# Attention output scaled beside the experts, two blocks of it kept on chip, and a later turn of the closing weights

## The chip, the cores and the metric

The kernel runs on one NeuronCore of a Trainium2 chip. The metric is the device time of one execution in microseconds. The core has TensorE (PE in the profile; PEld is its weight load), VectorE (DVE), ScalarE (ACT), GpSimd (POOL) and SyncE (SP), each with its own instruction queue, and 16 DMA engines that all queues share.

## The reference

Two layers act on x, 4 rows of 1024 tokens of 256 values, everything in fp32:

```
xn = layernorm(x)
s  = attention(xn)                    # 16 heads of 16, causal softmax, then Wout
g  = silu(moe(xn))                    # 8 experts of 256 -> 1024 -> 256, top 2, 640 tokens per expert
x  = x + s * g
xn = layernorm(x)
s  = recurrence(xn @ W_in + b_in) @ C + xn * D     # h[t] = A*h[t-1] + B*u[t],  A = -exp(log_A)
g  = silu(ffn(xn))                    # int32 weights times 1/127, hidden width 768, silu(gate) * up
x  = x + s * g
```

What matters here is s of the first layer. With the softmax written as weights over their sum, the kernel first makes the unnormalised output of each head and the sum of its weights per token, and must multiply one by the reciprocal of the other before the product with Wout.

## The kernel before, in words

Every fp32 product is made of three: operands are split into a high part (a ScalarE cast to fp32r) and a low part (a VectorE subtraction), and `split_product` (lines 107 to 109) multiplies high by high, high by low and low by high. So each matrix and each activation passes a cast and a subtraction before TensorE may use it.

The program has four stages, one block each, with all engines meeting between them. At the start of each, GpSimd adds a constant to each of that stage's semaphores (`prime`, line 64), and an engine's first wait passes when its own is primed.

1. `build_project`: layer norm, q, k, v, router.
2. `build_attend`: scores, exponentials, values. Per unit of four heads ScalarE copies the result to `outT`, and SyncE stores 16 rows per head to `attn_t` and one row of weight sums to `weight_sums` in DRAM (lines 790 and 792). SyncE ends the stage with waits on these stores (`out_kept`).
3. `build_experts`: for each expert, `gate_up` makes 16 steps (8 chunks of the hidden width by two halves of the queue). A step is twelve products on TensorE (`gps`, `ups`), Silu on ScalarE (`act_out`), `hidden` on VectorE, the cast `hhi` on ScalarE, the subtraction `hlo` on VectorE. TensorE may start step n once `hidden` of step n-2 is there. Then `down` makes five row tiles; ScalarE copies each to one of two `rows` buffers and SyncE stores it. Meanwhile the next expert's weights come in and are split. SyncE's order in an expert is: the next queue, three weight loads, five stores. In expert 0 the weight sums are turned into reciprocals on VectorE and stored to `shares_t`.
   In the last expert SyncE loads the closing stage's integer weights and three square matrices instead (`load_next`), GpSimd multiplies the integers by 1/127 (line 1192), and TensorE turns them in 18 groups of two blocks (`turn_next`, line 1202) between the steps of `gate_up`: `beside(n)` gives the groups that stand behind step n. ScalarE casts a turned group and VectorE subtracts (both `split<-tps`). Two buffers `tps` are used in turn: group n waits for `next_lo` of group n-2.
4. `build_finish`: first the attention output is projected in eight blocks of 512 tokens, then a loop over eight blocks does the rest. For each block of the projection, SyncE loads `attn_t` (512 KB) and, by two broadcasts, the shares (2 x 256 KB); GpSimd multiplies them in place (`scale_attn`, line 1581); ScalarE casts (`attn_hi`, line 1684); VectorE subtracts (`attn_lo`, line 1768); TensorE makes 24 products (`project`); ScalarE keeps them (line 1688). The load of block n waits for `attn_lo` of block n-2, as there are two buffers (they are the recurrence's `state`). GpSimd's queue also holds the gathers of the expert answers (line 1561, eight indirect DMAs for each block), and VectorE's queue holds `mix(0)`, which needs the first gather, between `attn_lo` of blocks 1 and 2. Four blocks on stand `add_first`, the statistics and `fxn` of block 0. Only when all eight blocks are kept does TensorE turn `fxn` (line 1620) and the loop begins.

The last part of the loop is the same in both kernels.

## Time and profile before

| | |
|---|---|
| median of three timed runs | 1414.5 us (1412.37 to 1417.4) |
| the profiled execution's own time, its span | 1413.8 us, 1412.0 us |
| TensorE busy, instructions | 1234.5 us (87%), 8011 |
| VectorE, ScalarE, GpSimd busy | 995.5, 699.1, 358.9 us |
| projection ahead of the closing loop | 1063 to 1144 us from the span's start |
| last expert's gate and up products | 1001.5 to 1046 us |

### The profile page before, as it was taken

To read this page: it belongs to the slowest core of one execution; us is meant where nothing else is said; L and a number is where in the kernel's file an instruction comes from. 1 tells how busy PE (TensorE), PEld (TensorE's weight loads), DVE (VectorE), ACT (ScalarE), POOL (GpSimd) and SP (SyncE) were. 2 spreads that over 40 slices of the span, in tenths; PEclk is the share of its full clock that TensorE was granted. 3 is DMA by queue.
4 is the path that set the end of the run, shared out by engine and by line. 5 is a ranking of instruction groups with operands and counts; after the bars stand their busy time and mean duration, and the time that the engine had idled before them with its cause. 6 is when DMAs were issued, how large, how long until landed. Compare 5 with 4: busy or idle time off the path is not lost. (4 is left out here: it accounts for less than half of the span.)

```text
span 1412.0 us, 22937 instructions
## 1 busy us (share of the span) xinstructions
PE 1234.5 (87%) x8011; PEld 871.7 (62%) x8011; DVE 995.5 (71%) x2544; ACT 699.1 (50%) x1462; POOL 358.9 (25%) x386
## 2 busy tenths in 40 slices
PE   6777557999999999998699999999792579999998
PEld 5666312333333333332599999999792568888887
DVE  7799877999999999881356455564451368888873
ACT  3355303777877777878345445554341323333332
POOL 1066370122112112685000000000304444444110
PEclk7599856999999999999799999999896789999999
DMA  8068797445654664512403333133305612222100
GB/s 293 2 159 177 150 167 149 66 63 80 89 79 64 91 93 63 92 54 65 150 24 119 120 127 112 41 111 120 108 12 163 180 42 61 60 68 71 42 15 31
DMA packets 107316, 133.27 MB, mean 94 GB/s; under 512 B 30580, under 2 KB 77366, under 8 KB 107200
## 3 DMA queue, kind: packets, MB, share of 16 engines
q1 hardware_dynamic: 100576, 117.36, 36.4%
q0 software_dynamic: 6144, 13.65, 3.7%
q10 hardware_dynamic: 480, 0.79, 0.4%
q8 instruction: 64, 1.05, 0.3%
q14 instruction: 52, 0.43, 0.1%
HBM read 89.53 MB, written 44.96 MB: 95 GB/s over the span
## 5 line engine op out<-in xcount | busy, mean ns | idle before, releaser
L955 ACT ACTIVATE probs<-scoreT 128x512 f32<-128x512 f32 (+3 forms) x768 | 326.3, 496 | 116.3 <-PE scoreT L912 111.0
L874 PE MATMUL score<-kst,qst 96*128 96x512 bf16 (+3 forms) x768 | 252.3, 345 | 28.7 <-DMA vst<-v_rows 22.6
L980 DVE CUSTOM_DVE_ANT_0 score<-score,queue 128x512 f32<-128x512 f32 (+3 forms) x512 | 246.3, 507 | 42.5 <-PE score L874 36.1
L912 PE MATMUL scoreT<-qst,kst 99*128 99x512 bf16 (+3 forms) x768 | 239.1, 333 | 11.2 <-issue 6.9
L912 PEld LDWEIGHTS scoreT<-qst,kst 99*128 99x128 bf16 x768 | 73.3, 98 | 195.9 <-ACT probs L955 139.7
L984 DVE TENSOR_REDUCE rowmax<-score 128x1 f32<-128x512 f32 x256 | 175.6, 686 | 7.7 <-PE score L874 7.6
L893 PE MATMUL outps<-probs,vst 128*17 128x512 f32 (+3 forms) x1536 | 162.0, 494 | 4.3 <-POOL probs L840 2.8
L840 POOL TENSOR_SCALAR_AFFINE_SELECT probs<-probs 128x512 f32<-128x512 f32 x128 | 81.7, 638 | 320.5 <-ACT probs L955 320.4
L874 PEld LDWEIGHTS score<-kst,qst 96*128 96x128 bf16 x768 | 75.9, 99 | 90.3 <-DMA vst<-v_rows 23.1
L1286 ACT CAST hhi<-hidden 128x320 fp32r<-128x320 f32 x128 | 59.0, 461 | 125.4 <-DVE hidden L1341 125.4
L1345 DVE TENSOR_TENSOR hlo<-hidden,hhi 128x320 fp32r<-128x320 f32 x128 | 65.2, 509 | 76.4 <-ACT hhi L1286 76.4
L1341 DVE TENSOR_TENSOR hidden<-act_out,ups 128x320 f32<-128x320 f32 x128 | 62.4, 487 | 63.6 <-ACT act_out L1282 40.3
L107 PE MATMUL yps<-split,fhhi 128*128 128x256 f32 x224 | 66.7, 298 | 39.7 <-DVE fhlo L1768 37.5
L1192 POOL TENSOR_SCALAR fresh<-fresh 128x1536 f32<-128x1536 int32 x2 | 8.2, 4094 | 332.2 <-DMA fresh<-in_L_attn_Wout 332.2
L980 DVE DVE_READ_ACCUMULATOR2_ANT rowmax<- 128x1 f32 x512 | 72.7, 142 | 0.0
L1713 ACT CAST fhhi<-fhidden 128x512 fp32r<-128x512 f32 x48 | 29.8, 621 | 86.3 <-DVE fhidden L1845 86.3
L107 PEld LDWEIGHTS yps<-split,fhhi 128*128 128x128 f32 x224 | 45.8, 204 | 41.4 <-DVE fhlo L1768 38.4
L1561 POOL DMA_INDIRECT answer<-answers,index x64 | 64.1, 1002 | 23.5 <-issue 17.1
L820 POOL DMA_INDIRECT queues<-xn_all,slots x64 | 63.0, 984 | 15.7 <-issue 13.6
L108 PE MATMUL yps<-split,fhlo 128*128 128x256 f32 x224 | 65.9, 294 | 0.0
L109 PE MATMUL yps<-split,fhhi 128*128 128x256 f32 x224 | 65.8, 294 | 0.0
L893 PEld LDWEIGHTS outps<-probs,vst 128*17 128x17 f32 x1536 | 25.9, 95 | 64.4 <-ACT probs L955 49.6
(279 smaller groups left out, 3207.7 us busy)
## 6 DMA issues: line engine op xcount, KB each, us to landing
qk_parts<-parts SPq DMA_DIRECT2D x32, 384.0 KB, 2.8
qst<-qk_parts SPq DMA_DIRECT2D x96, 128.0 KB, 7.3
kst<-qk_parts SPq DMA_DIRECT2D x90, 128.0 KB, 7.9
fresh<-in_L_ffn_wg SPq DMA_DIRECT2D x8, 1024.0 KB, 7.3
fresh<-in_L_ffn_wu SPq DMA_DIRECT2D x8, 1024.0 KB, 9.5
raw<-in_L_ffn_wd SPq DMA_DIRECT2D x8, 1024.0 KB, 11.5
queues<-zeros SPq DMA_DIRECT2D x10, 512.0 KB, 7.5
queue<-queues SPq DMA_DIRECT2D x8, 640.0 KB, 4.8
```

The source lines that it names most:

```text
L107: nc.tensor.matmul(out, left[0], right[0], start=first, stop=False)
L108: nc.tensor.matmul(out, left[1], right[0], start=False, stop=False)
L109: return nc.tensor.matmul(out, left[0], right[1], start=False, stop=last)
L840: nc.gpsimd.affine_select(out=tile, in_=tile, compare_op=ALU.is_ge, fill=0.0, base=0, pattern=[[0, 4], [1, P]], channel_multiplier=-1).the ...
L874: nc.tensor.matmul(bank[:, 0:width], qst[q][0:STACK, h, qt * P:(qt + 1) * P], kst[q][0:STACK, h, k0:k0 + width], start=True, stop=True).th ...
L893: mm = nc.tensor.matmul(outps[32 * h:32 * h + VW, off:BANK], vst[q][:, j, h * VW:(h + 1) * VW], probs[s % 3][:, h, off:BANK], start=j == 0 ...
L912: nc.tensor.matmul(scoreT[m % NTURNED][:, off:BANK], kst[q][:, h, j * P:(j + 1) * P], qst[q][:, h, qc * BANK + off:(qc + 1) * BANK], start ...
L955: nc.scalar.activation(probs[s % 3][:, h, off:BANK], scoreT[m % NTURNED][:, off:BANK], ACT.Exp).then_inc(exp_done, 1)
L980: nc.vector.tensor_tensor_reduce(out=bank, in0=bank, in1=causal[:, BANK - width:BANK], scale=1.0, scalar=-3e38, op0=ALU.add, op1=ALU.max, ...
L984: nc.vector.tensor_reduce(top, bank, AX.X, ALU.max).then_inc(max_done, 1)
L1345: nc.vector.tensor_tensor(hlo[:, f, cols], hidden[n % 2][:, :], hhi[:, f, cols].bitcast(F32), ALU.subtract).then_inc(hlo_done, 1)
L1561: nc.gpsimd.indirect_dma_start(answer[k][s][:, t, :], None, g.answers, bass.IndirectOffsetOnAxis(ap=index[s][:, k, t:t + 1], axis=0)).then ...
```

## The change

Five things, in the order of the program.

1. SyncE no longer ends the attention stage with the waits for `out_kept`. It waits for them in the expert stage, behind the load of `wd` and ahead of that of the sums.
2. In each expert e the attention output of one block is scaled: SyncE loads the block and its shares behind the next expert's weights (`load_attn(e)`), GpSimd multiplies, and in the next expert SyncE stores the result back to `attn_t` (`keep_attn`). Expert 0 does so after a wait for the store of the reciprocals. The order is blocks 2 to 7, then 0 and 1.
3. Blocks 0 and 1 are not stored: they stay in the two `state` buffers, which are now allocated outside both stages.
4. The 18 turns of the last expert stand behind steps 5 to 15 instead of 0 to 15. GpSimd's eighth multiplication stands behind the scaling of the integers.
5. The closing stage begins with x, the vectors and `dmat`; it loads six blocks without shares, and GpSimd begins with the gathers.

```diff
@@ build_attend
-        out_kept = [sem(f"out_kept{n}") for n in range(2)]
+        out_kept = g.out_kept
@@ sync
                 slots(sp, slot)
-                for qc in range(2):
-                    sp.wait_ge(out_kept[qc], PRIME + KEPT * B * QUADS)
                 sp.wait_ge(first_queue_in, 16)
@@ build_experts
+NEXT_STEPS = 11
+SCALE_ORDER = [2, 3, 4, 5, 6, 7, 0, 1]
         def beside(n):
-            return range(len(groups) * n // GU, len(groups) * (n + 1) // GU)
+            n -= GU - NEXT_STEPS
+            return range(len(groups) * n // NEXT_STEPS, len(groups) * (n + 1) // NEXT_STEPS) if n >= 0 else range(0)
@@ sync
+                def load_attn(j):
+                    if j >= 2:
+                        sp.wait_ge(attn_out[j % 2], PRIME + 16 * (j // 2))
+                    sp.dma_start(g.state[j % 2][:, :, :], g.attn_t[:, tokens(j)].rearrange("(c p) t -> p c t", p=P)).then_inc(attn_in[j % 2], 16)
+                    for c in range(KC):
+                        heads = g.shares[c * P // DH:(c + 1) * P // DH, tokens(j)]
+                        sp.dma_start(shares[j % 2][:, c, :], heads.unsqueeze(1).broadcast_to([P // DH, DH, CHUNK])).then_inc(attn_in[j % 2], 16)
+
+                def keep_attn(j):
+                    sp.wait_ge(attn_scaled, PRIME + j + 1)
+                    sp.dma_start(g.attn_t[:, tokens(j)].rearrange("(c p) t -> p c t", p=P), g.state[j % 2][:, :, :]).then_inc(attn_out[j % 2], 16)
                     if more:
                         load_queue(e + 1)
                         load_weights(e + 1)
+                    if not more:
+                        load_next()
                     if e == 0:
                         sp.wait_ge(sums_turned, PRIME + 1)
                         sp.dma_start(g.shares.rearrange("h (a t) -> (h a) t", a=P // H), sums[:, :]).then_inc(sums_out, 16)
-                    if not more:
-                        load_next()
+                        sp.wait_ge(sums_out, PRIME + 16)
+                    if e >= 1 and e - 1 < 2 * B - 2:
+                        keep_attn(e - 1)
+                    load_attn(e)
                     for t in range(CT):
                         store(e, t, (s + t) % 2)
...
+                    for qc in range(2):
+                        sp.wait_ge(g.out_kept[qc], KEPT * B * QUADS)
                     sp.dma_start(sums[:, :], g.weight_sums.rearrange("h (a t) -> (h a) t", a=P // H)).then_inc(sums_in, 16)
@@ gpsimd
+                def scale_attn(j):
+                    pool.wait_ge(attn_in[j % 2], PRIME + 16 * (1 + KC) * (j // 2 + 1))
+                    nc.gpsimd.tensor_tensor(g.state[j % 2][:, :, :], g.state[j % 2][:, :, :], shares[j % 2][:, :, :],
+                                            ALU.mult).then_inc(attn_scaled, 1)
+                for j in range(2 * B - 1):
+                    scale_attn(j)
                 for m in range(MATS):
...
+                scale_attn(2 * B - 1)
@@ build_finish, sync
                 def first():
-                    load_attn(0, 0)
-                    load_attn(1, 1)
                     load_x(0, 0)
@@ gpsimd
                 def first():
-                    scale_attn(0, 0, 0)
                     gather(0, 0, 0)
-                    scale_attn(1, 1, 0)
-                    scale_attn(2, 0, 1)
                     nc.gpsimd.memset(rstd_power[:, :], -0.5).then_inc(power_set, 1)
                     pool.wait_ge(power_set, PRIME + 1)
-                    scale_attn(3, 1, 1)
                     gather(1, 1, 0)
-                    for n in range(B, 2 * B):
-                        scale_attn(n, n % 2, n // 2)
@@ scalar
                 def attn_hi(n, s):
-                    act.wait_ge(attn_scaled, PRIME + n + 1)
+                    if n >= 2:
+                        act.wait_ge(attn_in[s], PRIME + 16 * (n // 2))
```

What this does to the order of instructions is seen at three places. The first is ScalarE in the last expert, from its first step; `act_out` is the Silu, `hhi` the cast of a step, and `split<-tps` the cast of a turned group. Before:

```order
L1282 ACTIVATE act_out<-gps 128x320
L1286 CAST hhi<-hidden 128x320
L1292 CAST split<-tps 128x256
L1282 ACTIVATE act_out<-gps 128x320
L1286 CAST hhi<-hidden 128x320
```

After, in its steps 4 to 6:

```order
L1318 ACTIVATE act_out<-gps 128x320
L1322 CAST hhi<-hidden 128x320
L1318 ACTIVATE act_out<-gps 128x320
L1322 CAST hhi<-hidden 128x320
L1328 CAST split<-tps 128x256
L1318 ACTIVATE act_out<-gps 128x320
L1322 CAST hhi<-hidden 128x320
L1328 CAST split<-tps 128x256 x2
```

Steps 0 to 4 have no turned group, and from step 5 on the numbers are 1, 2, 1, 2, 2, 1, 2, 2, 1, 2, 2.

The second is GpSimd from the expert stage to the start of the closing stage; `fresh` and `raw` hold the integers, `state` an attention block. Before:

```order
L1192 TENSOR_SCALAR fresh<-fresh 128x1536 x2
L1192 TENSOR_SCALAR raw<-raw 128x1536
L1132 UNCONDITIONAL_BRANCH
L1547 UNCONDITIONAL_BRANCH
L1581 TENSOR_TENSOR state<-state,shares 128x1024
L1556 COPY index<-slots 128x8
L1561 DMA answer<-answers,index 128x256 x8
L1581 TENSOR_TENSOR state<-state,shares 128x1024 x2
L1588 MEMSET rstd_power 128x4
```

After:

```order
L1220 TENSOR_TENSOR state<-state,shares 128x1024 x7
L1227 TENSOR_SCALAR fresh<-fresh 128x1536 x2
L1227 TENSOR_SCALAR raw<-raw 128x1536
L1220 TENSOR_TENSOR state<-state,shares 128x1024
L1138 UNCONDITIONAL_BRANCH
L1576 UNCONDITIONAL_BRANCH
L1585 COPY index<-slots 128x8
L1590 DMA answer<-answers,index 128x256 x8
L1610 MEMSET rstd_power 128x4
```

All eight multiplications have moved ahead of the end of the expert stage, and the first gather stands first behind it.

The third is SyncE at the start of the closing stage. Before:

```order
L1513 DMA state<-attn_t 128x2x512
L1516 DMA shares<-shares_t 128x1x512 x2
L1513 DMA state<-attn_t 128x2x512
L1516 DMA shares<-shares_t 128x1x512 x2
L1520 DMA fresh<-in_L_attn_x 128x4x256
L1535 DMA vecs<-in_L_attn_b_in 128x2x1
L1535 DMA vecs<-in_L_attn_B_vec 128x2x1
L1535 DMA vecs<-in_L_attn_log_A 128x2x1
L1537 DMA dmat<-in_L_attn_D 128x256
```

After:

```order
L1551 DMA fresh<-in_L_attn_x 128x4x256
L1564 DMA vecs<-in_L_attn_b_in 128x2x1
L1564 DMA vecs<-in_L_attn_B_vec 128x2x1
L1564 DMA vecs<-in_L_attn_log_A 128x2x1
L1566 DMA dmat<-in_L_attn_D 128x256
L1551 DMA fresh<-in_L_attn_x 128x4x256
L1547 DMA state<-attn_t 128x2x512 x6
```

Six DMAs ahead of the vectors are gone, and the loads of a block are one DMA instead of three.

## Rows read from the trace of the kernel before

**Rows 1.** Stretches: length, busy us (instructions) of each engine, granted clock, DMA share, GB/s.

```profile
960.00:1002.50 42.50, 42.50 (x316) 42.50 (x316) 24.08 (x40) 20.99 (x44) 0.00 (x0) 1.00 0.29 103
1002.50:1018.00 15.50, 6.33 (x34) 6.06 (x33) 2.27 (x5) 2.65 (x7) 9.53 (x3) 0.67 0.66 212
1063.00:1145.00 82.00, 36.63 (x198) 34.92 (x199) 27.82 (x46) 19.67 (x20) 43.10 (x33) 0.67 0.53 151
1145.00:1412.00 267.00, 255.49 (x1500) 223.18 (x1498) 205.29 (x357) 87.06 (x128) 77.66 (x65) 0.99 0.18 50
```

**Rows 2.** Chain of waits, closing stage: start, us, what.

```profile
1065.62 8.00 DMA shares<-shares_t
...
1093.95 5.72 DMA shares<-shares_t
```

**Rows 3.** Attention to experts: SyncE's longest wait there, its first issue, TensorE's first turn.

```profile
SPq L810 <- DMA weight_sums<-outT: 0.9, 1, 0.9
...
682.30 0.40 SPq L1171 DMA_DIRECT2D raw<-in_L_ffn_wd  x1
...
684.97 1.11 PE L1210 MATMUL tps<-ident,queue 128*128 128x128 f32 x4 [8.14 <-POOLq L1185]
```

**Rows 4.** Expert 1: products, issue of its stores, and landing times of loads.

```profile
741.50:769.60 28.10, 28.10 (x197) 28.10 (x196) 15.50 (x32) 12.82 (x33) 0.00 (x0) 1.00 0.41 138
...
771.86 12.47 SPq L1148 DMA_DIRECT2D answers<-rows  x5
...
raw<-in_L_ffn_wd SPq DMA_DIRECT2D x8, 1024.0 KB, 11.5
...
queue<-queues SPq DMA_DIRECT2D x8, 640.0 KB, 4.8
```

**Rows 5.** Last expert: the stretch, GpSimd's scalings, TensorE's wait, one long `hlo`.

```profile
1001.50:1046.30 44.80, 34.76 (x231) 33.68 (x230) 22.08 (x47) 17.46 (x48) 12.24 (x3) 0.89 0.23 74
...
1008.47 8.18 POOL L1192 TENSOR_SCALAR fresh<-fresh 128x1536 f32<-128x1536 int32 x2 [332.20 <-DMA fresh<-in_L_attn_Wout]
1016.63 4.08 POOL L1192 TENSOR_SCALAR raw<-raw 128x1536 f32<-128x1536 int32 x1
...
1012.64 0.69 PE L1202 MATMUL tps<-ident,fresh 128*128 128x128 f32 x2 [9.17 <-POOL fresh L1192]
1013.66 0.47 PE L109 MATMUL gps<-qlo,whi 128*128 128x320 f32 x1
...
1017.62 2.57 DVE L1345 TENSOR_TENSOR hlo<-hidden,hhi 128x320 fp32r<-128x320 f32 x1 [0.60 <-ACT hhi L1286]
```

**Rows 6.** Last expert: ScalarE's `hhi` casts ahead of and behind the two-turn step.

```profile
1030.03 0.46 ACT L1286 CAST hhi<-hidden 128x320 fp32r<-128x320 f32 x1 [0.74 <-DVE hidden L1341]
...
1032.54 0.46 ACT L1286 CAST hhi<-hidden 128x320 fp32r<-128x320 f32 x1 [1.02 <-DVE hidden L1341]
```

**Rows 7.** GpSimd: multiplication (ns min/median/max), priming, one slow issue, gathers' landing.

```profile
L1581 POOL TENSOR_TENSOR state<-state,shares x8: 2338/2356/2862, 1073.7 to 1131.8; 128x1024 f32<-128x1024 f32 x8
...
L64 POOLq EVENT_SEMAPHORE  x141: 17/17/17, 2.4 to 1066.7; - x141
...
1082.14 1.95 POOL L1561 DMA_INDIRECT answer<-answers,index  x1 [0.30 <-issue]
...
answer<-answers,index POOLq DMA_INDIRECT x19, 4.4
```

**Rows 8.** Closing stage, the steps of the walk: decay, first product, two `fhlo`, first turn.

```profile
1080.81 0.20 ACT L1736 ACTIVATE decay<-vecs 128x2 f32<-128x2 f32 x1 [16.17 <-DMA dmat<-in_L_attn_D]
...
1083.33 0.58 PE L107 MATMUL yps<-split,fhhi 128*128 128x256 f32 x1 [22.57 <-DVE fhlo L1768]
...
1098.02 1.22 DVE L1768 TENSOR_TENSOR fhlo<-state,fhhi 128x1024 fp32r<-128x1024 f32 x1
...
1116.37 2.27 DVE L1768 TENSOR_TENSOR fhlo<-state,fhhi 128x1024 fp32r<-128x1024 f32 x1 [11.84 <-ACT fhhi L1684]
...
1144.29 0.88 PE L1620 MATMUL ftps<-ident,fxn 128*128 128x128 f32 x6 [1.10 <-ACT projected L1688]
```

More of the change, by code:

```diff
@@ L676 @@
 EARLY = 20
+KEPT = 16 * 2 * 4
 def build_attend(nc, g, wg, wu):
@@ L1102, in build_experts @@
         next_lo = sem("next_lo")
+        shares = [sb(f"shares{n}", [P, KC, CHUNK]) for n in range(2)]
         sums_in = sem("sums_in")
+        attn_in = [sem(f"eattn_in{n}") for n in range(2)]
+        attn_scaled = sem("eattn_scaled")
+        attn_out = [sem(f"eattn_out{n}") for n in range(2)]
         sums_turned = sem("sums_turned")
@@ L1424, in build_finish @@
         drive = sb("drive", [P, KC, CHUNK])
-        state = two("state", [P, KC, CHUNK])
+        state = g.state
         shi, slo = sb("shi", [P, KC, CHUNK], F32R), sb("slo", [P, KC, CHUNK], F32R)
@@ L1435, in build_finish @@
         attn = state
-        shares = two("shares", [P, KC, CHUNK])
         ahi, alo = [[part[:, s * KC:(s + 1) * KC, :] for s in range(2)] for part in (hhi, hlo)]
@@ L1451, in build_finish @@
         gate1_done = sem("gate1_done")
-        attn_scaled = sem("attn_scaled")
         ahi_done = sem("ahi_done")
@@ L1925, in build @@
         g.slots = ctx.enter_context(nc.sbuf_tensor("slots", [P, TOPK, NT], U32))
+        g.out_kept = [ctx.enter_context(nc.semaphore(f"out_kept{n}")) for n in range(2)]
         build_constants(nc, ctx, g)
```

25 lines of the change are left out of this document (11 added, 14 removed).

## The prediction

> **What bounds the kernel now.** I read the stretches first [rows 1]. Inside an expert (960 to 1002.5) TensorE is busy for all of its 42.5 us at the full clock, so nothing done on GpSimd or SyncE there can save time; it can only cost. Two stretches are different. Between 1002.5 and 1018 TensorE works 6.3 of 15.5 us: it stands at the first turn of the closing stage's weights until GpSimd has scaled them. And between 1063 and 1145, where the attention output is projected before the closing loop starts, it works 36.6 of 82 us, at a mean clock of 0.67. After 1145 it is busy for 255 of 267 us again. The chain of waits says who holds these 82 us [rows 2]: loads of `shares`, then GpSimd's multiplication, with the index gathers on the same queue between them. The change takes both out of this stretch, so the gain is to be looked for there; what comes after follows as a block.
>
> The sum is made against the profiled execution's own 1413.8 us (span 1412.0); the median of the three timed runs, 1414.5, is 0.7 above it.
>
> **A. Attention to experts: -0.5 us.** SyncE closed the attention stage with a wait for the last stores, 0.9 us [rows 3]; now it stands ahead of the load of `sums`, which is not needed before 725. Against that GpSimd primes five more semaphores ahead of the one that releases TensorE's first turn. Priming some 30 takes from 682.3 to 684.97, 0.09 each, so +0.4.
>
> **B. Scaling beside the experts: +2.4 us.** Per expert SyncE gets up to four more DMAs (keep 0.5 MB, load 0.5 MB, two broadcasts of 0.25 MB) behind the weights of the next expert and ahead of its five stores. In expert 1 the weights are issued from 741, the last lands 11.5 us after its issue, about 754 [rows 4]; in the closing stage 1 MB of attention and shares landed 5.7 to 8.0 us after the last of its issues, which take 1.6 themselves [rows 2]; so the 1.5 MB land by about 764, and the first store of that expert is issued at 771.9. That is eight microseconds of cover, and beyond it the two row buffers give 2.9 us each before TensorE waits. In expert 0 the stores also stand behind the round trip of `sums` (725.8 + 0.3 + 2.1) and three issues, some 1.6: first store at 730 instead of 726.2. Its buffer is wanted for the third tile at 734.0, so nothing.
>
> GpSimd's eight multiplications of 2.36 us [rows 7] are not free, though. VectorE's `hlo` subtraction reads two tiles of SBUF; it takes 0.49 us, but the one that met a GpSimd operation took 2.57: started at 1017.62, 1 us into the third scaling [rows 5]. Likewise `fhlo` took 2.27 instead of 1.22 under a multiplication [rows 8]. Meanwhile `hidden` and `split`, with one input in PSUM, kept their 0.49 and 0.42. So a multiplication inside the gate and up products delays one `hlo` by up to 2.36. What can TensorE take? A step lasts 1.76 (16 steps in the 28.1 us from 741.5) [rows 4]. `hidden` ends 0.7 after its product and TensorE needs it 1.76 after; 0.2 more lies between `hlo` and the next `hidden`: slack about 1.3. Delays lie between 1.1 and 2.36 (an operation that meets a running `hlo` waits for it first), so the loss is 0 to 1.1, mean 0.4. The multiplications of experts 1 to 6 start near 762, inside the products, and that of expert 0 falls in its down product, where VectorE is done: 6 x 0.4 = 2.4, bounds 0 and 6.6.
>
> The Trainium skill (page "SBUF — State Buffer", section "Who interferes with whom") has the same as a rule, and it speaks against this change: VectorE instructions with two SBUF inputs and GpSimd instructions that read SBUF exclude each other for a whole instruction. The trace agrees on who is held, yet the 2.57 us `hlo` ended 0.5 us before the 4.08 us scaling did, so it was let in after 3.1 us of it. Held for the whole of it, as the page has it, C below would be some 2 us dearer and the sum an estimated 1383.6.
>
> **C. Last expert: -2.6 us.** Its gate and up products run from 1001.5 to 1046.1, 44.6 us: 16 steps of 1.76 (28.2), 18 turns of 0.21 (3.8), the wait of 9.17 and then twelve products at the 1.2 GHz level (each recorded at 0.47 instead of 0.31, together 1.4 us more), the rest small [rows 5, 6]. Now no turn stands in steps 0 to 4 and 18 stand in the last 11: seven steps have two, four have one. Were that all, it would be 5 x 1.76, 0.5 of waiting (first turn due at 1012.1, weights scaled at 1012.6), 7 x 2.5 and 4 x 1.95 (the one two-turn step inside the row took 2.51, its neighbours 1.98): 34.6 us, 10.0 saved. But in the kernel before, TensorE's wait had emptied VectorE during the first two scalings; only the third met an `hlo`. Now all three (1008.5 to 1020.7, unmoved, because the integers' load is issued at the same point) meet working steps. I walk it with the 3.1 us hold: `hlo` 3 is due at 1009.9, gets in at 1011.7; `hlo` 4 due 1013.3, gets in 1015.8; `hlo` 5 due 1017.4, gets in 1019.9, and its `lo` for the first turn ends at 1020.7. TensorE's third turn needs that buffer: it stands from 1015.2 to 1020.8. After such a pause it runs at the lower level, as it did after 9.17 us [rows 5]: step 7 takes 3.2 us and ends at 1024.3, about when the eighth multiplication (1021 to 1023.3) lets go. Eight steps remain, six with two turns: 15 + 3.9, end at 1043.6. That is 42.0 instead of 44.6. Bounds: -10.0 (nobody held) and +1.0 (two-turn steps at 3.0).
>
> **D. Start of the closing stage: -31.5 us.** All from its start at 1063.3 in the old time.
> - Before, the three vectors and `dmat` stood behind 2.5 MB and landed at 1080.8; that released the first `ahi` cast (`fhhi` in the rows) and the first product at 1083.33 [rows 8]. Now only one 0.5 MB load is ahead. Five issues of about 0.6 from 1064.5, landing 4.5 later like the 640 KB of a queue [rows 4]: decay at about 1072 (bounds 1070 and 1075). Blocks 0 and 1 lie in `state`. First product at 1074.5; its 24 products take 5.1 us at the lower level and 2.8 at 2.4 GHz.
> - GpSimd's first work is now the gather. It primes until 1066.7, then index and eight issues 1.25 apart: 1067.8 to 1077.6, with about 1 us more for each `fhlo` beneath it (one issue under a `fhlo` took 1.95 instead of 0.95 [rows 7]): 1079. Landing 4.4 after the issue, at the median: 1081.5. `mix` of block 0 stands in VectorE's queue ahead of `fhlo` 2 and waits for that. It is the new late one: 1081.5 + 3.2 of mixing + 1.2 gives `fhlo` 2 done at 1085.9; it was 1099.2. Bounds 1083 and 1088.
> - From there six blocks use two buffers: `fhlo` n done, SyncE wakes and issues (0.8), 0.5 MB instead of 1 MB lands. 640 KB landed in 4.8 [rows 4], so 4.5; then cast 1.04 and `fhlo` 1.22: 7.6 per two blocks. On ScalarE the first gate (1.28 + 1.06) and on VectorE `add_first`, the statistics and `fxn` (2.4, 2.0, 2.2) stand between them as before. Walking it, `fhlo` 3 ends 1087.1, 4 at 1093.3, 5 at 1100.4, 6 at 1103.5, 7 at 1107.8; the product of block 7 (4.6 before, partly at the lower level) and the copy 1.0 end at 1113. The turn of `fxn` began at 1144.29. Saved 31.5; bounds 26 (loads as slow as before's 7.3) and 36 (products at full clock, gather landing early).
>
> The Trainium skill, same section, holds that descriptor writing needs GpSimd's write side, which a two-input subtraction does not take. The 1.95 us issue speaks against it here; by the rule the gather would be through 2 us sooner.
>
> **Sum:** -0.5 + 2.4 - 2.6 - 31.5 = -32.2; 1413.8 - 32.2 = 1381.6 us.
>
> **The rivals.**
> - *GpSimd holds nobody up for long* (SBUF operations slip between each other, or the scalings land where VectorE has slack): B is 0, C is -10.0. For it: only one long `hlo` is on record, and TensorE lost just 0.5 us to it. Against: two tiles show it. 1413.8 - 0.5 - 10.0 - 31.5 = 1371.8. Chance 0.20.
> - *The projection keeps a wait of its own*: 1 MB of gathers shares the DMA engines with the attention loads, each load takes 7.3 again (2.5 rounds of 2.8, 7 us) and `mix` starts 4 later. D is -20.5: 1392.6. For it: the DMA share of 0.53 over the stretch, twice that of the experts [rows 1]. Against: of what was moved there 5 MB of 12.5 go. Chance 0.17.
> - *The stores stand behind the new transfers*: SyncE issues in order; if keep, load and broadcasts of an expert were not through when its second row is ready, ScalarE and then TensorE would wait in every expert. It decides from 1.5 MB taking over 25 us (753 to 772, and two buffers of 2.9); at 31 us each of seven experts loses 6: 1381.6 + 42 = 1423.6, slower than before. Against: 11 us at the rates of [rows 2]. Chance 0.03.
>
> Forecast 0.60, own range 1374 to 1389. With the first two rivals the range is 1367 to 1393. All cases but the last are faster by far more than 0.3% (4.2 us), which is about what a measurement can tell here: faster 0.96, same 0.01, slower 0.03.
>
> **What would show it.** Right: the first product of the closing stage some 20 - 9 = 11 us behind its start instead of 20; VectorE idle before `answer`, released by the gather; the turn of `fxn` about 50 us behind the start instead of 81; three `hlo` of 2 to 3.5 us around 1009 to 1021 and TensorE waiting for VectorE's `split` there, not for GpSimd; one `hlo` over 1 us in each of experts 1 to 6. Wrong: `hlo` at 0.49 everywhere (first rival), waits of ScalarE's `fhhi` for `attn_t` loads of over 6 us (second), waits of `rows` for `answers` (third). If the stretch up to the turn shrinks by under 20 us, D's walk is wrong as a whole.

## The result, and the profile after

The changed kernel takes 1391.7 us (median of 4 runs, 1387.4 to 1393.7) against 1414.9 for the kernel before, timed beside it: a ratio of 0.983, 95% interval 0.980 to 0.986. It is faster by 1.7%. That is 10 us slower than forecast: inside the wide range (1367 to 1393, which counts the rivals), but 2.7 us outside the forecast's own (1374 to 1389). So a good part of this section is about where the ten went. The profiled execution took 1391.8 us, its span is 1389.8.

The same stretches as in [rows 1], from the kernel after (length, busy us and instructions of PE, PEld, DVE, ACT, POOL, granted clock, DMA share, GB/s): the seventh expert, the first 15.5 us of the last one, all of its gate and up products, the projection from the start of the closing stage to the turn of `fxn`, the rest.

```profile
963.00:1005.00 42.00, 41.86 (x307) 41.59 (x306) 25.31 (x40) 21.16 (x45) 2.41 (x1) 1.00 0.41 141
1008.50:1024.00 15.50, 12.19 (x83) 11.68 (x81) 10.32 (x12) 5.21 (x14) 8.86 (x3) 1.00 0.81 277
1007.50:1049.50 42.00, 35.37 (x231) 33.75 (x230) 28.98 (x47) 17.43 (x48) 14.57 (x4) 0.92 0.31 104
1066.60:1122.00 55.40, 32.01 (x192) 30.99 (x192) 24.17 (x46) 19.38 (x20) 26.30 (x26) 0.75 0.48 133
1122.80:1389.80 267.00, 255.43 (x1500) 223.31 (x1497) 205.28 (x357) 87.01 (x128) 75.54 (x63) 0.99 0.18 48
```

At the start of the last expert TensorE works 12.2 of 15.5 us instead of 6.3, but over all of its products it is still idle for 6.6 of 42 us. The projection is shorter, with the mean clock at 0.75 instead of 0.67, but TensorE is still idle for 23 of its 55 us. By stage:

| stage | before | after | change | forecast |
|---|---|---|---|---|
| up to the last values product of attention (untouched) | 676.4 | 678.6 | +2.2 | 0 |
| from there to the first turn of the experts (A) | 8.56 | 8.47 | -0.1 | -0.5 |
| first gate product of expert 0 to that of expert 7 (B) | 311.5 | 315.4 | +3.9 | +2.4 |
| gate and up products of the last expert (C) | 44.6 | 41.8 | -2.8 | -2.6 |
| its down product | 17.2 | 17.2 | 0 | 0 |
| closing stage up to the turn of `fxn` (D) | 80.9 | 55.4 | -25.5 | -31.5 |
| from there to the end | 267.7 | 267.8 | 0 | 0 |
| span | 1412.0 | 1389.8 | -22.2 | -32.2 |

Left out are the 5.0 us from the first turn to the first gate product of expert 0, alike in both.

**B.** The multiplications of experts 1 to 6 stand inside the gate and up products, and each of them kept one `hlo`. GpSimd's timeline after (start, us, engine, line, tiles, idle before and releaser):

```profile
738.87 2.37 POOL L1220 TENSOR_TENSOR state<-state,shares 128x1024 f32<-128x1024 f32 x1 [60.38 <-DMA shares<-shares_t]
762.64 2.42 POOL L1220 TENSOR_TENSOR state<-state,shares 128x1024 f32<-128x1024 f32 x1 [21.39 <-DMA shares<-shares_t]
...
852.56 2.41 POOL L1220 TENSOR_TENSOR state<-state,shares 128x1024 f32<-128x1024 f32 x1 [43.99 <-DMA shares<-shares_t]
```

VectorE's `hlo` of experts 1 to 6 in one row (count; ns min/median/max), one of the long ones, and the one wait of ScalarE's copies to `rows` for a store (of 32 waits; us, times), with its row:

```profile
L1381 DVE TENSOR_TENSOR hlo<-hidden,hhi x96: 491/493/2587, 745.7 to 993.5; 128x320 fp32r<-128x320 f32 x96
...
L1381 DVE TENSOR_TENSOR hlo<-hidden,hhi x1: 2510/2510/2510, 852.8 to 852.8; 128x320 fp32r<-128x320 f32 x1
...
  DMA answers<-rows: 5.4, 1
...
739.24 0.37 ACT L1342 COPY rows<-dps 128x256 f32<-128x256 f32 x1 [5.38 <-DMA answers<-rows]
```

The longest `hlo` of experts 1 to 6 were 2.06, 1.50, 2.51, 2.08, 2.59 and 2.04 us, and the experts lost 0.44, 0, 0.88, 0.44, 0.96 and 0.41 us against 43.6 each: 3.1 together. In each the loss is what the `hlo` took above its own 0.49, less some 1.1 us; that is the slack of the chain (the prediction had 1.3).

The rest is in the down product of expert 0, which is 0.9 us longer from its first row copy to its last (16.7 instead of 15.8). The third row copy waited 5.38 us for a store that stood on SyncE's queue behind the attention load and landed 7.6 us after its issue, where the median of these five is 1.8. That wait had been costed at nothing. The 0.9 is a net figure. TensorE waits 1.97 us in this down product in both kernels, for a `qlo` that stands behind VectorE's reciprocals. In the 5 us behind that wait the granted clock was 0.66 in the kernel before, and 1.00 in this run. The experiments show both levels with and without the store's wait, and that the clock makes 1.5 us of difference: the store cost 2.4 here, and the clock gave back 1.5. Here is TensorE's first work behind the wait in the kernel after, then those 5 us before and after (the granted clock is third from the end):

```profile
728.04 0.44 PE L1246 MATMUL tps<-ident,queue 128*128 128x128 f32 x2 [1.97 <-DVE qlo L1367]
```

```profile
726.08:731.08 5.00, 5.00 (x30) 5.00 (x31) 4.88 (x4) 2.32 (x3) 0.00 (x0) 0.66 0.24 82
728.04:733.04 5.00, 5.00 (x42) 5.00 (x43) 5.00 (x5) 3.83 (x5) 0.00 (x0) 1.00 0.54 166
```

**C.** VectorE, then TensorE, then GpSimd in the last expert after, to be read against [rows 5]:

```profile
1015.92 2.80 DVE L1381 TENSOR_TENSOR hlo<-hidden,hhi 128x320 fp32r<-128x320 f32 x1 [0.59 <-ACT hhi L1322]
...
1019.71 3.07 DVE L1381 TENSOR_TENSOR hlo<-hidden,hhi 128x320 fp32r<-128x320 f32 x1 [0.59 <-ACT hhi L1322]
...
1023.77 3.06 DVE L1381 TENSOR_TENSOR hlo<-hidden,hhi 128x320 fp32r<-128x320 f32 x1 [0.59 <-ACT hhi L1322]
...
1028.16 1.90 DVE L1381 TENSOR_TENSOR hlo<-hidden,hhi 128x320 fp32r<-128x320 f32 x1 [0.59 <-ACT hhi L1322]
...
1027.32 0.66 PE L1238 MATMUL tps<-ident,fresh 128*128 128x128 f32 x2 [5.60 <-DVE split L1387]
...
1015.14 8.17 POOL L1227 TENSOR_SCALAR fresh<-fresh 128x1536 f32<-128x1536 int32 x2 [27.48 <-DMA fresh<-in_L_attn_Wout]
1023.29 4.07 POOL L1227 TENSOR_SCALAR raw<-raw 128x1536 f32<-128x1536 int32 x1
1027.35 2.36 POOL L1220 TENSOR_TENSOR state<-state,shares 128x1024 f32<-128x1024 f32 x1
```

Each of the three scalings and the eighth multiplication keeps one `hlo`, and TensorE stands 5.6 us for VectorE's `split`, as long as the walk had it. The first `hlo` ends at 1018.72, while the first scaling runs until about 1019.2: again let in 3.1 us into a scaling of 4.08.

**D.** ScalarE, TensorE, VectorE and GpSimd in the projection after, with its start (the table load) first. The rows that answer are [rows 7, 8].

```profile
1066.61 1.28 ACT L1756 ACT_TABLE_LOAD   x1 [2.19 <-PEq L1138]
1074.38 0.20 ACT L1756 ACTIVATE decay<-vecs 128x2 f32<-128x2 f32 x1 [6.49 <-DMA dmat<-in_L_attn_D]
...
1096.47 1.01 ACT L1708 COPY projected<-yps 128x1024 f32<-128x1024 f32 x1 [9.04 <-PE yps L109]
1097.38 1.05 ACT L1704 CAST fhhi<-state 128x1024 fp32r<-128x1024 f32 x1
...
1111.14 1.01 ACT L1708 COPY projected<-up_bank 128x1024 f32<-128x1024 f32 x1 [5.63 <-PE up_bank L109]
1112.06 1.05 ACT L1704 CAST fhhi<-state 128x1024 fp32r<-128x1024 f32 x1
...
1076.90 0.58 PE L107 MATMUL yps<-split,fhhi 128*128 128x256 f32 x1 [12.89 <-DVE fhlo L1788]
1090.95 0.58 PE L107 MATMUL yps<-split,fhhi 128*128 128x256 f32 x1 [5.51 <-DVE fhlo L1788]
...
1080.47 0.95 POOL L1590 DMA_INDIRECT answer<-answers,index  x1 [0.30 <-issue]
...
1086.47 1.20 DVE L1778 TENSOR_SCALAR answer<-answer,share 128x256 f32<-128x256 f32 x4 [8.41 <-DMA answer<-answers,index]
...
1112.82 2.37 POOL L1599 TENSOR_TENSOR side<-fxn,dmat 128x1024 f32<-128x1024 f32 x1 [2.30 <-DVE fxn L1835]
...
1113.14 3.13 DVE L1788 TENSOR_TENSOR fhlo<-state,fhhi 128x1024 fp32r<-128x1024 f32 x1 [0.41 <-ACT fhhi L1704]
```

What the reader is to see: VectorE stood 8.41 us in front of `mix`, with `fhlo` 2 behind it in its queue; TensorE stood too and ran the next product on the lower level (granted clock 0.50 from 1090.95 to 1096.05; its first matmul is recorded at 0.58 us, where later ones are 0.38); ScalarE's copy of that product waited 9.04 us, with the cast of block 4 behind it. The last `fhlo` then met GpSimd's `side`.

### The profile page after: what moved, and what is told of

The parts are those of the page before. It is cut to its first block and busy times, and to the rows that moved or that the text cites. A ratio compares the mean times of both kernels' runs of the same rounds, so it can differ in the third digit from the quotient of the medians.

```text
span 1389.8 us, 22947 instructions
## 1 busy us (share of the span) xinstructions
PE 1234.7 (89%) x8011; PEld 870.6 (63%) x8011; DVE 1006.8 (72%) x2544; ACT 698.2 (50%) x1462; POOL 359.7 (26%) x386
## 5 line engine op out<-in xcount | busy, mean ns | idle before, releaser
L910 PE MATMUL scoreT<-qst,kst 99*128 99x512 bf16 (+3 forms) x768 | 238.9, 333 | 12.2 <-issue 7.9
L1381 DVE TENSOR_TENSOR hlo<-hidden,hhi 128x320 fp32r<-128x320 f32 x128 | 81.7, 638 | 76.3 <-ACT hhi L1322 76.3
L1377 DVE TENSOR_TENSOR hidden<-act_out,ups 128x320 f32<-128x320 f32 x128 | 62.2, 486 | 56.6 <-ACT act_out L1318 34.6
L1220 POOL TENSOR_TENSOR state<-state,shares 128x1024 f32<-128x1024 f32 x8 | 19.2, 2399 | 292.3 <-DMA shares<-shares_t 292.3
L818 POOL DMA_INDIRECT queues<-xn_all,slots x64 | 62.9, 983 | 15.7 <-issue 14.1
```

The costliest lines, as they stand in the source:

```text
L910: nc.tensor.matmul(scoreT[m % NTURNED][:, off:BANK], kst[q][:, h, j * P:(j + 1) * P], qst[q][:, h, qc * BANK + off:(qc + 1) * BANK], start ...
L1381: nc.vector.tensor_tensor(hlo[:, f, cols], hidden[n % 2][:, :], hhi[:, f, cols].bitcast(F32), ALU.subtract).then_inc(hlo_done, 1)
```

## The experiments

Each kernel was timed with the kernel before beside it: after_again, pieces, nomul and mixlate against 1417.7 us; steps16, nokeep, actscale and combo against 1415.2; steps16p, combo_again and combo_warm against 1416.8. Edits are against the changed kernel, with the main lines shown.

**The changed kernel once more.** No edit.

> The changed kernel once more, as the yardstick for the others. All theories: seven experts (first gate product of expert 0 to that of expert 7) 315.4 us, last gate and up products 41.8, start of the closing stage to the turn of fxn 55.4, each within 0.5; the loss in expert 0 (its third row copy waits 5.4 us for a store) comes again, since it is an order in SyncE's queue and not chance.

Measured: 1387.3 us, ratio 0.979 (0.976 to 0.982); span 1385.9. Closing stage 56.1 and last expert 41.5 as in the first run, but experts 0 to 6 took 312.3 instead of 315.4. ScalarE's row copy waited 4.43 us for a store again, yet expert 0 took no longer than in the kernel before (down product 15.7 us instead of 15.8); the longest `hlo` of experts 1 to 6 was 1.96 us, and they lost 0.9 us instead of 3.1. So the held `hlo` cost by where in a 1.76 us step the multiplication happens to begin, and two profiled runs of one kernel differ by 2.2 us for it. Half of the expectation seemed to fall: the wait is there each time, the loss against the kernel before is not. But the clock behind TensorE's 1.97 us wait was 1.00 here too, and a down product at that level without a store's wait takes 14.3 us (combo), so the store cost 1.4 us in this run as well, hidden by the clock.

**GpSimd's operations in pieces of 512 columns.**

```diff
-                    nc.gpsimd.tensor_tensor(g.state[j % 2][:, :, :], g.state[j % 2][:, :, :], shares[j % 2][:, :, :],
-                                            ALU.mult).then_inc(attn_scaled, 1)
+                    for c in range(KC):
+                        nc.gpsimd.tensor_tensor(g.state[j % 2][:, c, :], g.state[j % 2][:, c, :], shares[j % 2][:, c, :],
+                                                ALU.mult).then_inc(attn_scaled, 1)
...
-                    nc.gpsimd.tensor_scalar(raw[m][:, 0:WHOLE], raw[m][:, 0:WHOLE].bitcast(I32), SCALE, None,
-                                            ALU.mult).then_inc(scaled_done, 1)
+                    for p in range(0, WHOLE, BANK):
+                        nc.gpsimd.tensor_scalar(raw[m][:, p:p + BANK], raw[m][:, p:p + BANK].bitcast(I32), SCALE, None,
+                                                ALU.mult).then_inc(scaled_done, 1)
```

The waits on `attn_scaled` and `scaled_done` count the pieces.

> GpSimd's integer scaling is cut into nine operations of 512 columns (about 1.4 us each) instead of three of 1536, its multiplications into halves of 512 (about 1.2 us each). Theory (a GpSimd operation that reads SBUF holds VectorE's two-input subtraction until that operation is through, and lets it in between two operations): no hlo over 2 us, each hold under the slack of 1.3; last gate and up products from 41.8 to 36 to 38 us, seven experts from 315.4 to 312.5. Rival 1 (GpSimd keeps the port as long as it has work queued): hlo gets longer, 42 to 46 us. Rival 2 (the two-turn steps themselves are what costs, 2.5 to 3.0 each): 41 and 315.4, nothing gained.

Measured: 1379.2 us, ratio 0.973 (0.970 to 0.975). All `hlo` of this kernel in one row, and GpSimd's scalings (six pieces of the first two matrices, three of the third):

```profile
L1383 DVE TENSOR_TENSOR hlo<-hidden,hhi x128: 491/492/1555, 695.8 to 1039.5; 128x320 fp32r<-128x320 f32 x128
...
1011.45 9.02 POOL L1229 TENSOR_SCALAR fresh<-fresh 128x512 f32<-128x512 int32 x6 [27.66 <-DMA fresh<-in_L_attn_Wout]
1020.43 4.45 POOL L1229 TENSOR_SCALAR raw<-raw 128x512 f32<-128x512 int32 x3
```

GpSimd works longer (13.5 us instead of 12.2), and yet no `hlo` takes over 1.56. The last expert's products take 34.8 us instead of 41.8, experts 1 to 6 take 43.63 each: held `hlo` are still there, but none by more than the slack of 1.1. If the two engines merely shared a rate, more GpSimd time would have meant a longer wait; what counts is the length of one operation, and VectorE gets in between two. The hold costs 7.0 us in C, the step at the lower clock behind TensorE's wait included, and 34.8 is close to the 34.6 that the prediction gave for "nobody held".

**No multiplication beside the experts.** This kernel leaves out the multiplication by the shares; loads and stores stay.

```diff
-                    nc.gpsimd.tensor_tensor(g.state[j % 2][:, :, :], g.state[j % 2][:, :, :], shares[j % 2][:, :, :],
-                                            ALU.mult).then_inc(attn_scaled, 1)
+                    pool.sem_inc(attn_scaled, 1)
```

> The eight multiplications of the attention output by its shares are left out (GpSimd only counts on); all transfers stay. Theory: six holds go, seven experts from 315.4 to 312.3 (3.1 less); what stays above the 311.5 of before is expert 0's wait for a store. Last gate and up products 41.8 to 41 (the hold of 1.4 by the eighth goes). Rival (the added transfers slow weights or engines in the experts): 315 as before. The closing stage is not touched: 55.4.

Measured: 1386.7 us, ratio 0.978 (0.975 to 0.981). Its `hlo` in experts 1 to 6:

```profile
L1380 DVE TENSOR_TENSOR hlo<-hidden,hhi x96: 492/493/495, 745.1 to 989.6; 128x320 fp32r<-128x320 f32 x96
```

Experts 1 to 6 take 43.63 each, though all the new transfers are there: these cost nothing from expert 1 on. Expert 0's down product takes 16.6 us against 15.8 before, both with the clock at 0.66 behind TensorE's wait, so that loss belongs to the transfers. The last expert, where the scalings remain, is unchanged (41.6).

**`mix` of the first block two places later in VectorE's queue.**

```diff
                         attn_lo(n, n % 2)
-                        if n == 1:
+                        if n == 3:
                             mix(0, 0, 0)
```

> In VectorE's queue mix(0) stands behind the fourth fhlo of the closing stage instead of the second. Theory (fhlo 2 waits 8.4 us behind mix for the gather, and TensorE, idle meanwhile, then runs block 2 at the lower clock, 5.1 instead of 2.8): first fhlo after the second one at 18 us behind the stage's start instead of 23, start to turn from 55.4 to 48.5. Rival (the loads of attention blocks, or the gathers' DMA traffic, bound the projection, and mix only fills their time): 53 to 55.4. Experts as in the changed kernel.

Measured: 1380.4 us, ratio 0.973 (0.970 to 0.976). The projection takes 46.8 us instead of 55.4 and 56.1. VectorE in this kernel:

```profile
1081.85 1.23 DVE L1788 TENSOR_TENSOR fhlo<-state,fhhi 128x1024 fp32r<-128x1024 f32 x1 [5.57 <-ACT fhhi L1704]
1084.65 1.23 DVE L1788 TENSOR_TENSOR fhlo<-state,fhhi 128x1024 fp32r<-128x1024 f32 x1 [1.57 <-ACT fhhi L1704]
1085.79 0.17 DVE L1774 COPY share<-weights 128x8 f32<-128x8 f32 x1
1085.99 1.34 DVE L1778 TENSOR_SCALAR answer<-answer,share 128x256 f32<-128x256 f32 x4
...
1102.61 3.36 DVE L1788 TENSOR_TENSOR fhlo<-state,fhhi 128x1024 fp32r<-128x1024 f32 x1 [0.16 <-ACT fhhi L1704]
```

`fhlo` 2 and 3 are through before `mix`, which now waits for nothing. The prediction rightly had `mix` as the late one at the head of the queue; that one place in the queue holds 9 us was not in it, since its walk let the later blocks follow at the pace of their loads. (The kernel as a whole gained 7 us on the repeat, 1387.3 to 1380.4; experts 1 to 6 happened to lose 3.1 us here instead of 0.9.)

**Turns spread over all 16 steps again.** The experts' half of the change undone, first as it stands, then with GpSimd in pieces.

```diff
-NEXT_STEPS = 11
+NEXT_STEPS = 16
```

> The changed kernel with the 18 turns spread over all 16 steps again, as before the change; everything else stays. Theory: TensorE waits some 9 us at the first turn, as before, which keeps VectorE empty under the first two scalings; the third and the eighth multiplication meet one hlo each. Last gate and up products 41.8 to 44.6 or 45.5. So the later turn by itself is worth 3 to 4 us, not the 10 that the arithmetic without holds gives. Rival (the later turn hides the scaling in full, and what the changed kernel lost went elsewhere): 50 or more.

> GpSimd in pieces of 512 columns, but the 18 turns over all 16 steps as before the change. Theory: with the holds gone, the first turn's wait for the scaled weights (9.2 us, then 1.4 at the lower clock) is all that is left of the old loss: last gate and up products 43 to 45, against 34.8 with the later turn. So the later turn is worth 9 to 10 us where GpSimd holds nobody, and 4 where it does (45.85 against 41.8). Rival (the pieces alone made the gain and the later turn adds little): under 40.

Measured: 1390.9 us, ratio 0.983 (0.980 to 0.985), where the kernel after had 0.983 and 0.979, so the whole time alone doesn't tell the two apart; with pieces 1389.4, ratio 0.982 (0.980 to 0.984), against 0.973 for pieces with 11 steps. TensorE's first turn in the two:

```profile
1014.00 0.69 PE L1238 MATMUL tps<-ident,fresh 128*128 128x128 f32 x2 [9.01 <-POOL fresh L1227]
```

```profile
1013.20 0.69 PE L1240 MATMUL tps<-ident,fresh 128*128 128x128 f32 x2 [9.67 <-POOL fresh L1229]
```

The wait for GpSimd is back at its old size [rows 5]. The last expert's products take 45.9 us instead of 41.8, and 44.2 instead of 34.8 with pieces. So turning the weights later is worth 4 us in this stretch of the kernel as it is, and 9.4 once the hold is gone: the hold ate 5 of the 9.

**Blocks 0 and 1 stored and loaded like the others.**

```diff
-SCALE_ORDER = [2, 3, 4, 5, 6, 7, 0, 1]
+SCALE_ORDER = [0, 1, 2, 3, 4, 5, 6, 7]
...
-                    if e >= 1 and e - 1 < 2 * B - 2:
+                    if e >= 1:
                         keep_attn(e - 1)
...
-                sp.wait_ge(attn_scaled, PRIME + 2 * B)
+                keep_attn(2 * B - 1)
+                for n in range(2):
+                    sp.wait_ge(attn_out[n], PRIME + 16 * B)
...
                 def first():
+                    load_attn(0, 0)
+                    load_attn(1, 1)
                     load_x(0, 0)
...
                 def attn_hi(n, s):
-                    if n >= 2:
-                        act.wait_ge(attn_in[s], PRIME + 16 * (n // 2))
+                    act.wait_ge(attn_in[s], PRIME + 16 * (n // 2 + 1))
```

> All eight blocks are stored back to attn_t and loaded again in the closing stage, blocks 0 and 1 ahead of x and the vectors as before the change; shares and multiplications stay beside the experts. Theory (mix, waiting for the gather 20 us behind the stage's start, is what is late; the two blocks kept on chip only bring the first products forward): decay at 12 instead of 8, first product at 14 to 15 instead of 10.3, start to turn from 55.6 to 56 to 58. The last store adds up to 2 at the end of the expert stage. Rival (keeping them is a main part of the gain): 60 to 64.

Measured: 1390.9 us, ratio 0.983 (0.980 to 0.985). ScalarE at the start of the closing stage, and VectorE's `mix`:

```profile
1066.73 1.28 ACT L1759 ACT_TABLE_LOAD   x1 [3.68 <-PEq L1138]
1077.01 0.20 ACT L1759 ACTIVATE decay<-vecs 128x2 f32<-128x2 f32 x1 [9.00 <-DMA dmat<-in_L_attn_D]
...
1086.42 1.39 DVE L1781 TENSOR_SCALAR answer<-answer,share 128x256 f32<-128x256 f32 x4 [5.73 <-DMA answer<-answers,index]
```

The vectors landed 2.5 us later, but `mix` still began 19.7 us behind the start (19.9 with the blocks kept), and the projection took 54.5 us, no longer than 55.4. The last store costs 1.5 us between the stages (2.19 to 3.68 of idle time). From the last expert's down product to the end it is 341.8 us against 340.4 and 340.9: the blocks kept on chip are worth about 1 us while the gather is the later one, which is within what two runs of one kernel differ by.

**The three scalings on ScalarE.**

```diff
+SCALE_AT = [4, 6, 8]
...
-                for m in range(MATS):
-                    pool.wait_ge(raw_in[m], PRIME + 16 * (E + 2))
-                    nc.gpsimd.tensor_scalar(raw[m][:, 0:WHOLE], raw[m][:, 0:WHOLE].bitcast(I32), SCALE, None,
-                                            ALU.mult).then_inc(scaled_done, 1)
...
+                        if not more and n in SCALE_AT:
+                            m = SCALE_AT.index(n)
+                            act.wait_ge(raw_in[m], PRIME + 16 * (E + 2))
+                            nc.scalar.activation(raw[m][:, 0:WHOLE], raw[m][:, 0:WHOLE].bitcast(I32), ACT.Copy,
+                                                 scale=SCALE).then_inc(scaled_done, 1)
```

> The integers are scaled by ScalarE (one activation per matrix, behind steps 4, 6 and 8) instead of GpSimd. Theory of the hold: ScalarE shares nothing with VectorE, so no hlo is held by them; three activations of 1536 columns, some 1.4 us each, in ScalarE's queue, of which part lies in its idle time: last gate and up products from 41.8 to 35 to 38. With the pieces of GpSimd it was 34.8. Rival (VectorE's long hlo come from the tiles being written, not from GpSimd's port): hlo stays at 2 us and more, 41.

Measured: 1384.0 us, ratio 0.978 (0.975 to 0.980). ScalarE's first scaling, and the one `hlo` over a microsecond in the last expert, which the eighth multiplication (1022.78, 2.38 us) kept:

```profile
1014.99 1.48 ACT L1323 ACTIVATE fresh<-fresh 128x1536 f32<-128x1536 int32 x1
...
1023.21 2.30 DVE L1383 TENSOR_TENSOR hlo<-hidden,hhi 128x320 fp32r<-128x320 f32 x1 [0.60 <-ACT hhi L1319]
```

The products take 37.7 us: 4 less than in the kernel after, so it is GpSimd that holds VectorE and not the scaling as such. It is 3 more than with pieces; ScalarE's own 1.48 us three times and that one `hlo` are what the trace has for it, not separated.

**What the runs pointed to, together.** GpSimd in pieces, `mix` late, expert 0's stores ahead of its attention load, and the vectors ahead of x. The first two edits are those shown above.

```diff
-                    load_attn(e)
-                    for t in range(CT):
-                        store(e, t, (s + t) % 2)
+                    if e == 0:
+                        for t in range(CT):
+                            store(e, t, (s + t) % 2)
+                        load_attn(e)
+                    else:
+                        load_attn(e)
+                        for t in range(CT):
+                            store(e, t, (s + t) % 2)
...
                 def first():
-                    load_x(0, 0)
                     for n, v in enumerate((b_in, B_vec, log_A)):
...
+                    load_x(0, 0)
```

> Four edits together: GpSimd's operations in pieces of 512 columns, mix(0) behind the fourth fhlo, in expert 0 the five stores ahead of the attention load, and the vectors ahead of x in the closing stage. If they add: seven experts 311.6 (nothing held, no store waited for), last gate and up products 34.8, start to turn 46.8 less 1 to 2 for the earlier decay, 45; 1369 us in all, 0.966 of the kernel before. Rival (the pieces of the multiplication land late or the gains overlap): 1374 or more.

> The four edits again, as the yardstick: start to turn 41 to 43, seven experts 310 to 312, last gate and up products 34.8; 1364 to 1370 us.

Measured: 1366.6 us, ratio 0.967 (0.964 to 0.970), and 1367.5, ratio 0.966 (0.963 to 0.969): 20 to 25 us below the kernel after and 49 below the one before. Experts 0 to 6 take 309.9 and 309.6 us, the last one's products 34.8 in both. Expert 0's down product takes 14.3 us in both, and 15.8 in the kernel before. The stores ahead explain that nothing is lost; the 1.5 won is the clock, which was 1.00 in the 5 us behind TensorE's 1.97 us wait, as in the two runs of the changed kernel, and 0.66 in the kernel before. combo_warm below has the same order of stores with the clock at 0.66, and takes 15.8. What decides between the two levels behind the same wait is open. The 5 us in combo, then in combo_warm:

```profile
726.41:731.41 5.00, 5.00 (x42) 5.00 (x43) 5.00 (x5) 3.85 (x5) 0.00 (x0) 1.00 0.31 108
```

```profile
725.78:730.78 5.00, 5.00 (x30) 5.00 (x31) 5.00 (x4) 2.33 (x3) 0.00 (x0) 0.66 0.23 82
```
The projection took 41.2 us in the one profiled run and 46.3 in the other. VectorE's last `fhlo` and GpSimd's `side`, first run:

```profile
1088.20 1.22 DVE L1795 TENSOR_TENSOR fhlo<-state,fhhi 128x1024 fp32r<-128x1024 f32 x1
...
1088.37 3.32 POOL L1606 TENSOR_TENSOR side<-fxn,dmat 128x1024 f32<-128x1024 f32 x1 [2.29 <-DVE fxn L1842]
```

and second:

```profile
1088.86 3.12 DVE L1795 TENSOR_TENSOR fhlo<-state,fhhi 128x1024 fp32r<-128x1024 f32 x1 [0.41 <-ACT fhhi L1711]
...
1088.53 2.37 POOL L1606 TENSOR_TENSOR side<-fxn,dmat 128x1024 f32<-128x1024 f32 x1 [2.29 <-DVE fxn L1842]
```

Whoever starts first keeps the other. `fhlo` came 0.17 us ahead of `side` in the one and 0.33 behind in the other, and took 1.9 us more. That and the clock make up the 5 us. Counted from the stage's start, the second run was 1.3 us late by its fourth `fhlo`, behind a first product at the lower level (5.5 us from first to last matmul, 4.4 in the first run), and 0.5 more by the last `fhlo`; then come the 1.9, and 1.3 for the last product (4.4 us instead of 3.1).

**Combo with TensorE kept at work.** While it waits in the projection, TensorE multiplies the identity by itself: 48 products ahead of the first block, 14 ahead of each of the last three.

```diff
+                def keep_busy(count):
+                    for _ in range(count):
+                        nc.tensor.matmul(gps[0][:, 0:P], g.ident[:, :], g.ident[:, :], start=True, stop=True)
+
                 def first():
+                    keep_busy(48)
                     for n in range(2 * B):
                         project(n, n % 2)
+                        if 4 <= n < 7:
+                            keep_busy(14)
```

> The four edits, and TensorE multiplies the identity into an unused PSUM bank while it would stand idle in the projection: 48 products ahead of the first block, 14 behind blocks 4, 5 and 6. Theory (blocks 0, 1, 5 and 7 run partly at the 1.2 GHz level, because TensorE stood idle before them, and each costs up to 2.3 us more on the path): all blocks 2.8 us, start to turn from 41.2 to 36 to 38. Rival (the path is ScalarE's and VectorE's queues, and the lower clock is hidden in their waits): 40 to 42. The other stages as in combo_again.

Measured: 1371.4 us, ratio 0.969 (0.967 to 0.972), 4 us slower than combo_again beside it. TensorE, the added products (each recorded as two):

```profile
1053.33 12.59 PE L1692 MATMUL gate_bank<-ident 128*128 128x128 f32 x96 [2.64 <-PEq L1138]
...
1088.39 3.29 PE L1692 MATMUL gate_bank<-ident 128*128 128x128 f32 x28
```

From 1060 to 1100 the granted clock was 1.00, where ten-microsecond stretches of the two combo runs had 0.70 to 1.00, and the projection took 48.2 us, against 41.2 and 46.3. The filler was larger than the gaps: the `fhlo` for the last two blocks ended at 1088.3 and 1092.5, and each time 3.29 us of filler, begun just then or later, stood ahead of the product. It shows that the clock can be had at a price; what it is worth with a smaller filler stays open. Nor are the 4 us all the filler's: in the profiled runs 2.3 us lie in expert 0, which the edit does not touch and 1.5 of which are the clock told of above.

## Why the prediction held where it did, and where it did not

**The mechanism in the experts was right.** GpSimd keeps VectorE's subtraction of two SBUF tiles and lets the others pass (`hidden`, with one input in PSUM, stayed at 0.49 us at the mean); the rival without a hold (1371.8) fell with the first row of C, and pieces, nomul and actscale show the hold from three sides. Each of experts 1 to 6 has its one long `hlo`, in both runs of the kernel. C came out at -2.8 for -2.6, with the three long `hlo` and the wait of 5.6 us where the walk had them. (The walk's own terms, 1024.3 + 15 + 3.9, end at 1043.2 and not 1043.6, which makes -2.9.) TensorE's third turn was expected 19.3 us behind the stage's first product and came 19.8 behind it.

The Trainium skill (page "SBUF — State Buffer", section "Who interferes with whom") has the exclusion last for a whole instruction. The rows agree for the multiplication: the `hlo` of 853 ended 0.3 us after it. They disagree for the scaling of 1536 integers, where every `hlo` was let in 3.1 us into 4.08. The prediction had gone by that 3.1, and C followed it.

**B was mis-sized: 3.9 for 2.4.** Its main term, six times 0.4, measured 3.1 in one run and 0.9 in the other. Four more kernels have the same multiplications (mixlate 3.1, steps16 1.5, nokeep 3.3, actscale 2.3), and the mean of the six is 2.4: the term was right as a mean, and where one run falls depends on where in a step the multiplication begins. The step that failed was "its buffer is wanted for the third tile at 734.0, so nothing". The issue at 731.6 was as forecast (this run stood 2.1 us later than the old times), but the store was not through before 739.2, behind 1 MB that was on its way: what was reckoned was the time of the issue, and not that of the landing. Against down products at the same clock this term is 0.8 us in the run without multiplications (16.6 against 15.8, clock 0.66) and 2.4 in the profiled one (16.7 against 14.3, clock 1.00).

**D was the large miss: -25.5 for -31.5,** half a microsecond outside its own bounds. The steps behind the start of the stage:

| | forecast | measured |
|---|---|---|
| `decay` | 8.7 | 7.8 |
| first product | 11.2 | 10.3 |
| `mix` of block 0 begins | 18.2 | 19.9 |
| `fhlo` 4 done | 30.0 | 33.1 |
| `fhlo` 6 done | 40.2 | 43.0 |
| `fhlo` 7 done | 44.5 | 49.7 |
| turn of `fxn` | 49.4 | 55.4 |

The order of causes was right: the vectors no longer hold, GpSimd's gather does. Three sizes were off. The gather landed 5.9 us behind its last issue and not 4.4, the median of 19 in the kernel before (+1.7 at `mix`); why it took longer is not shown. (The prediction's "1079" and "landing 4.4 after the issue: 1081.5" agree only if 1079 is the end of the last issue and the 4.4 run from its start at 1077.1, which is 13.8 us behind the stage's start. It began 13.9 behind. Added up as written, the line would give 1083.4, which is 20.1 behind the start and closer to what was measured, but by a slip.) From there the walk let the buffers' loads set the pace, and overlooked that ScalarE's queue runs in order: the cast of block 4 stands behind the copy of block 2, that copy behind a product which ran 5.1 us at the lower level, and this product behind `mix` (+1.4; up to `fhlo` 6 the run won 0.3 back). The same pair came again with block 7 behind block 5 (product 4.6 us), and its `fhlo` met `side` and took 3.13 instead of 1.2 (+2.4, of which 1.9 for `side`). The hold had been weighed in the experts and for the gathers, but not for `side`. The last 0.8 are small gaps between the steps (0.2) and rounding in the prediction (1107.8 + 4.6 + 1.0 had been put at 1113, and the 31.3 from there to 1144.29 at 31.5). `mixlate` shows that the first two hang on one thing, since it took them away with one move and gave 9 us back.

**The rival "the projection keeps a wait" gave 1392.6, within a microsecond of the time that was measured, by another way.** It had each load at 7.3 us, 7 us in all, `mix` 4 us later, and ScalarE's casts waiting for `attn_t`. The six loads landed 3.9 us after their issue at the median, `mix` was 1.7 late, and no cast waited for a load: ScalarE waited for products, 29.5 us in all between 1063 and 1122. A time that agrees says nothing for a mechanism.

**The rest.** Stores behind new transfers in every expert: no, one row copy waited, in expert 0 alone. A gave 0.1 of 0.5. SyncE's first issue of the expert stage comes 5.4 us behind the start of the last values product instead of 5.9, so taking the 0.9 us wait away gave 0.5; from that issue to the first turn it is 3.1 us instead of 2.7, the 0.4 that priming was put at. The 2.2 us ahead of A lie in code that the change does not touch, and other kernels with the same code there took 675.8 to 678.0 us, so they are counted as spread between runs. Together: 2.2 + 0.4 + 1.5 - 0.2 + 6.0 = 9.9 of the 10.2 us between forecast and profiled run.

## What to carry to other kernels

When work is moved to GpSimd beside a chain that runs through VectorE, the length of one GpSimd operation is what counts, not their sum: cut into 512 columns, the same work kept no `hlo` longer than the chain's slack here. When a wait is taken from the head of a stage, look at what stands second in each engine's queue, and move whatever waits for a transfer behind the work that does not (one line here, 9 us of the projection). And date a store by when it lands behind the transfers ahead of it, not by when it is issued. And before two profiled runs are compared to a microsecond, look at the granted clock of each stretch: here it moved one down product by 1.5 us.

## What the runs showed of the hardware

- VectorE gets in between two GpSimd operations that follow each other at once: no `hlo` over 1.56 us in pieces of about 1.5 us, 3.07 with one of 4.08.
- The hold works both ways, by who starts first: `side` took 3.32 us and not 2.37 when `fhlo` was 0.17 us ahead.
- ScalarE scales 128x1536 integers in 1.48 us where GpSimd takes 4.08, and the `hlo` that ran beneath one took its 0.49.
- Behind the same 1.97 us wait of TensorE in expert 0, the next 5 us were granted 0.66 in some runs (the kernel before, pieces, nomul, combo_warm) and 1.00 in others (both runs of the changed kernel, both of combo): 1.5 us.
- One indirect issue beneath a `fhlo` took 1.50 us instead of 0.95, where 1.95 was on record from before [rows 7]; two others took 1.19 and 1.35.
